# A Mamba stage of 40 rounds with a new order of slots, and other states for GpSimd's product

### What is the reference?

```python
x = _mamba(_ln(x), ...) + x
h = _gelu(_ln(x) @ mlp_w1.T + mlp_b1); x = h @ mlp_w2.T + mlp_b2 + x
# _mamba:
xin, z = split(x @ in_w.T);  xc = silu(conv_b + causal_conv4(xin))
dbl = xc @ xproj_w.T;        dtr, Bs, Cs = split(dbl, [8, 16, 16])
dt = softplus(dtr @ dtproj_w.T + dtproj_b);  A = -exp(A_log)
dA = exp(dt[..., None] * A);  dBx = dt[..., None] * Bs[:, :, None, :] * xc[..., None]
h = dA_t * h + dBx_t          # over time, for each of 16 states
y = (sum_s h * C + D_skip * xc) * silu(z);  return y @ out_w.T
```

### What was edited?

Three values are changed: the states whose product POOL makes (6 and 10 become 5 and 11), how many slots ahead it makes them (4 becomes 5), and the table of slots. No operation is added or taken away.

```diff
-        PSET = (6, 10)
+        PSET = (5, 11)
...
-        P_LEAD = 4
+        P_LEAD = 5
...
-        SLOT = dict(conv=(0, 1, 6), gates=7.5, in_z=7.5, xproj=8.5, rows=8.5, rest=10, mid=11.5, low=13, dtproj=9.5,
-                    softplus=(10, 10.5, 11), dt=12.5, u=12,
-                    ahead_c=12.5, ahead_sq=13, ahead_v=13.5, ahead_rs=14, ahead_xh=14.5, ahead_xn=15, ahead_conv=15.5,
-                    y=3, out=3.5, x=4, c=4.5, sq=5, v=5.5, rs=6, xh=6.5, mlp1=(7.5, 8), mlp2=10.5, x2=12)
+        SLOT = dict(conv=(0, 0.5, 6.0), gates=7.5, in_z=7.5, xproj=8.5, rows=9.0, rest=7, mid=9.5, low=8, dtproj=9.5,
+                    softplus=(9.5, 10.0, 10.5), dt=12.5, u=12, ahead_c=12.5, ahead_sq=13.0, ahead_v=13.0,
+                    ahead_rs=13.0, ahead_xh=14.5, ahead_xn=15.0, ahead_conv=15.5, y=3, out=3.0, x=4, c=3.5, sq=4.5,
+                    v=5.0, rs=7.0, xh=6.5, mlp1=(7.5, 8), mlp2=10.0, x2=13.0)
```

### Where does the old version spend its time?

One profiled execution on the slowest core, in us unless ns is written; L12 is line 12 of the kernel. 1 busy time (PEld: TensorE's weight loads), 2 busy tenths in 40 slices (PEclk: granted clock), 3 DMA queues, 4 the chain that ended last, 5 costly groups with the idle time before them and its releaser, 6 DMA issues.

```text
span 3496.1 us, 36775 instructions
## 1 busy us (share of the span) xinstructions
PE 2847.0 (81%) x8744; PEld 1455.9 (42%) x8744; DVE 2751.9 (79%) x2888; ACT 1898.0 (54%) x3518; POOL 2005.6 (57%) x916
## 2 busy tenths in 40 slices
PE   4788658888888888888888888888888876888875
PEld 2566323333333333333333333333333332777654
DVE  2655649989989898989989898998989896445356
ACT  2554446565665656565665656566565653444322
POOL 0000028787878878787877878787787883000022
PEclk8887679999999999999999999999999998777688
DMA  9000112222332323332223222223322333000012
GB/s 268 0 0 0 36 34 74 76 75 75 85 84 72 77 71 87 77 79 78 72 78 85 77 75 75 77 70 91 80 73 75 76 78 107 4 7 6 7 37 66
DMA packets 130536, 232.61 MB, mean 67 GB/s; under 512 B 16932, under 2 KB 121369, under 8 KB 129764
## 3 DMA queue, kind: packets, MB, share of 16 engines
q10 hardware_dynamic: 105600, 180.95, 20.0%
q1 hardware_dynamic: 22038, 46.21, 4.3%
q0 software_dynamic: 2752, 4.04, 0.4%
HBM read 202.18 MB, written 29.46 MB: 66 GB/s over the span
## 4 chain that ended last, share of the span: by engine, by line
PE 48%; DVE 21%; ACT 14%; issue 13%; ACTq 2%; DMA 1%; DVEq 1%; POOL 0%; SPq 0%; POOLq 0%
PE ps L939 13%; DVE arena L1992 6%; DVE ps L1981 6%; PE ps L895 6%; ACT arena L1441 3%; PE ps L903 2%; PE ps L1100 2%; PE ps L921 2%; PE ps L930 2%; PE ps L953 2%; PE ps L946 2%; PE ps L976 2%; PE ps L1088 2%; DVE arena L2000 1%; ACT L1500 1%
## 5 line engine op out<-in xcount | busy, mean ns | idle before, releaser
L1651 POOL TENSOR_TENSOR arena<-arena 128x968 f32<-128x968 f32 x640 | 1589.0, 2491 | 502.3 <-DVE arena L1992 489.6
L1992 DVE TENSOR_TENSOR_SCAN arena<-arena,ps 128x968 f32<-128x968 f32 x560 | 1214.6, 2169 | 43.3 <-DVE ps L1981 29.7
L939 PE MATMUL ps<-arena,ident 128*128 128x484 f32 x2560 | 1148.2, 571 | 42.6 <-DVE arena L2000 41.5
L1441 ACT ACTIVATE arena<-arena,nega 128x480 f32<-128x480 f32 x1280 | 810.3, 685 | 480.8 <-DVE arena L1992 471.1
L1981 DVE TENSOR_TENSOR ps<-arena,ps 128x968 f32<-128x968 f32 x560 | 654.7, 1169 | 156.6 <-PE ps L930 140.3
L939 PEld LDWEIGHTS ps<-arena,ident 128*128 128x128 f32 x2560 | 472.6, 190 | 446.2 <-issue 379.2
L930 PE MATMUL ps<-arena,sel 128*128 128x484 bf16 x560 | 209.8, 375 | 189.4 <-DVE ps L1981 189.4
L895 PE MATMUL ps<-arena,wk 128*128 128x484 f32 x640 | 290.0, 576 | 5.8 <-ACT arena L1364 5.8
L930 PEld LDWEIGHTS ps<-arena,sel 128*128 128x128 bf16 x560 | 53.8, 96 | 517.2 <-DVE ps L1981 484.0
L1672 POOL DMA_INDIRECT s_rows<-arena x32 | 34.3, 1071 | 372.0 <-DVE arena L2184 364.7
L1610 POOL PARTITION_ALL_REDUCE arena<-arena x1 | 0.4, 380 | 387.1 <-DVE arena L1914 387.1
(11 more groups left out here) (323 smaller groups left out, 4032.9 us busy)
## 6 DMA issues: line engine op xcount, KB each, us to landing
arena<-bc_rows ACTq DMA_DIRECT2D x720, 242.0 KB, 3.3
s_rows<-xs SPq DMA_DIRECT2D x1, 17424.0 KB, 48.4
arena<-w_dram SPq DMA_DIRECT2D x2, 2048.0 KB, 10.5
wp<-layers_dram SPq DMA_DIRECT2D x5, 518.0 KB, 4.1
wo<-layers_dram SPq DMA_DIRECT2D x5, 514.5 KB, 4.4
wk_rows<-arena SPq DMA_DIRECT2D x10, 256.0 KB, 2.0
wk<-wk_rows SPq DMA_DIRECT2D x5, 512.0 KB, 5.6
arena<-moe_rows_dram SPq DMA_DIRECT2D x1, 2560.0 KB, 18.3
```

The source lines that it names most:

```text
L939: mm = nc.tensor.matmul(bank(Y + i), ident[:], gq[:, n % DB, i, :], start=(n == 0), stop=False)
L1441: a = nc.scalar.activation(dA[:, n % DB, i, :].rearrange("p (b t) -> p b t", b=GB)[:, :, 1:T], dt[:, par, i, :].rearrange("p (b t) -> p b ...
L1651: nc.gpsimd.tensor_tensor(gq[:, n % DB, :, :], hs[:, n % DB, :, :], cb[:, n % DB:n % DB + 1, :].to_broadcast([P, 2, N]), ALU.mult)\
L1992: nc.vector.tensor_tensor_scan(hs[:, n % DB, :, :].rearrange("p i t -> p (i t)"), dA[:, n % DB, :, :].rearrange("p i t -> p (i t)"), pdb.r ...
```

### How long did it take before?

| what | value |
|---|---|
| time, median of 3 runs (lowest to highest) | 3503.59 us (3496.1 to 3512.85) |
| the profiled execution's own time / span of the profile | 3497.97 us / 3496.1 us |
| busy over the span: PE, DVE, ACT, POOL | 2847.0, 2751.9, 1898.0, 2005.6 us |
| `scan_h` on DVE with B from PE (L1992), x560 | 1214.6 us, 2169 ns each |
| `scan_h` on DVE for PSET (L1992), x80 | 177.3 us, 2216 ns each |
| `scan_db` on DVE (L1981), x560 | 654.7 us, 1169 ns each; idle before 156.6 us, 140.3 us of it for PE L930 |
| `gq` on POOL (L1651), x640 | 1589.0 us, 2491 ns each; idle before 502.3 us |
| one round near the middle (scan 9 starts at 1562.61 and, a round on, at 1623.48 us) | 60.9 us |
| mean granted TensorE clock | 0.927 |

### What was predicted before the run?

DVE was taken to set the pace of a round; 3.28 + 0.56 - 0.3 - 0.7 = 2.8 us saved, 2.1 kept, over 40 rounds 84 us, giving 3420 us, range 3380 to 3485.

### What happened to the run time?

Run time went down by 2.8%.

| | before | after |
|---|---|---|
| time, median (lowest to highest) | 3503.84 us (3496.1 to 3512.85), 4 runs | 3406.9 us (3404.02 to 3409.36), 4 runs |
| ratio after / before | | 0.9722 (95% interval 0.9697 to 0.9748) |
| span of the profile | 3496.1 us | 3407.5 us |
| from the first scan to the last in the profile | 2422.8 us | 2323.4 us |
| one round (mean of 35) | 60.90 us | 58.40 us |

What follows compares the result with a forecast made beforehand.

Steps and rivals of the forecast that it cites:

- State 12's wait goes: On DVE before the product of state 12: the 3.28 us gap a round vanishes, its spread standing earlier in PE's order.
- The residual's wait goes: On DVE before the residual: the output matmul ahead of the first sum removes the 0.56 us gap.
- State 10 needs a spread again and waits 0.3 us: On PE just behind the x projection: state 10 needs a spread again, costing some 0.3 us of waiting.
- POOL stands for ACT's casts and the scan of state 12 waits: POOL's remainder step at state 7 stands some 5 us; state 8's product runs late, costing DVE about 0.7 us.
- that allowance of 0.7 us: Gain a round cut from 2.8 to 2.1 us, for waits that move elsewhere in so tight an order.
- The strongest way to the other side: POOL's stall delays state 8's product 4 us more; round loses about 0.5 us, about 3525 us; slower by over 0.5%: 0.11.

### Why was the prediction right, and which of its sizes were off?

**The main cause.** Before the change, DVE idled 3.28 us of every round of 60.90 us before the product of state 12, because the matmul that spreads B for it stood in PE's order behind the dt projection, a sum and the second MLP matmul. Taking state 11 away from PE and DVE, in place of 10, puts that spread right behind the dt projection and gives DVE two scans to run meanwhile; the wait went to nothing. With the choice of states and POOL's lead alone, which were not tried apart, the kernel took 3420.38 us against 3502.65: 82 of the 97 us by the medians, 74 of 99 us from the first scan to the last. That PE's order made the wait was shown apart from the states: in the kernel before, with only the second MLP matmul (and the step that ends the MLP) put behind that spread, the wait fell from 3.28 to 1.66 us and the time to 3435.7 us.

**State 12's wait goes: right.** I gave it 3.28 us; after the change it was nothing.

**The residual's wait goes: right.** With the output matmul ahead of the first sum the 0.56 us (0.49 in every other round) vanished. With the states alone changed they stayed; with the table of slots alone they went.

**State 10 needs a spread again and waits 0.3 us: right,** 0.21 us measured. A wait that I did not name, 0.33 us before the product of state 9 in one round and 0.23 in the next, also went.

**POOL stands for ACT's casts and the scan of state 12 waits: right in mechanism, too small.** The step that makes the remainder of B was moved from state 10 to state 7, ahead of its input. I put the stand at some 5 us and the cost at 0.7; they were 6.28 and 1.00 us. With the remainder steps put back to where they were and all else new, the 1.00 us went, the round fell from 58.40 to 57.44 us and the time to 3363.31 us. So the change carried a part that cost it 35 to 44 us.

**Missed: the second normalisation waits 0.44 us.** The new table puts the inverse deviation behind the decay factors of state 9 and a DMA issue on ACT. That issue needs a buffer that POOL frees, and POOL freed it late, as its product ran 3.91 us beside the scan of state 5; ACT idled 1.13 us there. With that one slot moved back the 0.44 us went, the round fell by 0.52 us to 57.88, and the one run took 3377.19 us.

**The sum.** By the waits seen in one round: 3.28 + 0.56 + 0.33 - 0.21 - 1.00 - 0.44 = 2.52 us, against 2.50 measured; all of DVE's waits that the traces list between 900 and 2700 us fell from 5.3 to 2.8 us a round (I had put its idle time before at about 4.8). I had reckoned a gain of 2.8 and kept 2.1 "for waits that move elsewhere"; that allowance of 0.7 us was too large by about 0.4 us, and 3420 us lay 13 us above the measured 3406.9. That the 2.8 came so near is in part luck: a cost 0.3 us too small and one of 0.44 us not seen stand against 0.33 us of gain not seen. The strongest way to the other side, the product of state 8 coming 4 us later than reckoned, did not come, and was mis-sized: 4 us against a gain of 2.8 would be a loss of 1.2 us a round and some 3550 us, not the 0.5 and 3525 that I gave. POOL has the time to catch up: from state 3 of the next round on its products waited for DVE again (2.02 us there).

**The table of slots by itself** is worth little: with the old states it took 3490.12 us against 3502.65. It removes the residual's wait but leaves 2.9 to 3.0 us before state 12's product. It adds 0.54 to 0.58 us before the second normalisation and, in 24 rounds of 34, 0.26 to 0.71 us before the product of state 14 or 15 (0.45 us a round over 30 rounds), where TensorE's granted clock had fallen. Beside the new states the table is worth more, 59.02 to 58.40 us a round, or 25 us from the first scan to the last: it removes about 0.5 us before the residual, 0.99 us before the end of the MLP and the stretches at a lower clock that lengthen 11 rounds of 36 by 1.4 us, and adds the 1.00 and the 0.44 us. That the clock would play a part at all was not in the prediction; neither in the kernel before nor in the one after did it fall in these rounds (1.00 on average).

### What carries over to other kernels?

Where engines issue in program order and the pacing engine waits for a short step, look at what stands ahead of that step in its engine's order, and not at the step: here DVE waited 3.28 us for a matmul of 0.37 us. Read each new slot of a step against the time at which its input is ready in the old trace; a step put ahead of its input stops its whole engine (6.28 us on POOL), and the bill comes to the pacing engine only through a buffer several states on. When a table of many slots is changed at once, undo its parts one at a time: two of them here gave back 1.44 us a round. And read more than one round of a trace: with the states alone changed a single round shows 58.6 us, and 11 of 36 take 60.0.

### What did the runs show of the hardware that was not expected?

A POOL product with operands in SBUF takes about 1.6 to 2 us longer when DVE runs a scan with both operands in SBUF at the same time (3.91, 4.07 and 4.24 us against 2.25 to 2.27), and in the rounds shown the scan is not slowed (2.15 us); beside scans with one operand in PSUM neither is slowed. In the first and the last round of the kernel before it was the scan that stood (5.08 and 4.58 us), where POOL made products without a break. The first of the two, POOL and DVE:

```profile
528.91 2.30 POOL L1651 TENSOR_TENSOR arena<-arena 128x968 f32<-128x968 f32 x1
530.40 5.08 DVE L1992 TENSOR_TENSOR_SCAN arena<-arena 128x968 f32<-128x968 f32 x1
531.13 2.31 POOL L1651 TENSOR_TENSOR arena<-arena 128x968 f32<-128x968 f32 x1
```

The Trainium skill, "SBUF — State Buffer", section "SBUF: two separate sides", states an exclusive lock on a port pair shared by the two engines, which goes to whichever starts first. That the loser stands for about the whole of the other's instruction agrees. Two things here are not told by the order of the starts alone. In a round after the change the product's record starts at 1599.45, 0.02 us ahead of the scan's at 1599.47, and it was the product that stood; a tie as near as that does not show which of the two was first at the ports. And the scan at 530.40 stood for the end of one product and for the whole of the next, whose record starts 0.73 us after its own (that product ends at 533.44 us, the scan at 535.48).

TensorE's granted clock fell to its lower level (0.50) in some rounds and not in others behind the same idle gap. With the table of slots alone it fell behind a gap of 2.85 to 2.89 us in 26 rounds of 34, and in one of them made the next pair of matmuls 1.88 us instead of the 1.07 us that it took in the others where the clock was at 1.00. With the states alone it fell behind a gap of 1.99 us in 11 rounds of 36. In the kernel before, whose longest gap on PE between 720 and 2730 us is 1.83 us, in the one after (1.70 us) and in the one with the remainder put back (1.21 us) the clock stayed at 1.00 on average through these rounds.
